# A gated delta-rule layer with a routed FFN: the first unit's decays by way of memory, and both halves' decay tables in a row

### Which function is being tuned?

```python
# x: (4, 256, 256); H = 16 heads, DK = DV = 128, 8 decay groups of 16 key rows; E = 32 experts, 8 taken
mod = silu(c) @ wmod                      # six rows per batch: sa, ca, ga, sb, cb, gb
ga, gb = sign * max(abs, 0.25)            # the "gate rows"
h = layernorm(x) * (1 + ca) + sa
q, k, v = silu(causal_conv4(h @ Wq | Wk | Wv))     # q, k normalized per head
g = -exp(A_log) * softplus(h @ Wf1 @ Wf2 + dt_bias)      # log decay per head and group
beta = sigmoid(h @ Wb)
for t in range(256):                      # per batch and head, S is 128 x 128
    S = S * exp(g[t])[:, None]
    S = S + outer(k[t], beta[t] * (v[t] - k[t] @ S))
    o[t] = q[t] @ S
y = rmsnorm(o * silu(h @ Wg + bg)) * norm_w
x = x + ga * (y @ Wo)
h = layernorm(x) * (1 + cb) + sb
x = x + gb * (shared_ffn(h) + routed_experts(h))
```

### Which lines change?

Unit 0's tables go through memory as those of the other units do: `lev` is stored in four pairs of levels, and each pair is loaded back with `load_decay` once it is stored. The gate rows are stored to memory behind the loop. On VectorE `softplus(1)` follows `softplus(0)`; on TensorE and ScalarE the sums and tables of both halves stand in a row at the beginning, ahead of the matmuls and the exponential for beta, and ScalarE has its exponentials of both halves ahead of unit 0's SiLU. The PSUM banks are dealt out anew for that, and the waits follow.

```diff
-            TABLES = ((pM2, (pW[:, 0:HALF], pW[:, HALF:], pM1, pM3)), (pM3, (pA, pM3)))
+            TABLES = ((pM2, (pW[:, 0:HALF], pW[:, HALF:], pM2, pM3)), (pM1, (pA, pM1)))
...
# SP
-                    for lv in range(LEVELS):
-                        sp.wait_ge(s_lev, 4 if lv < 4 else 8)
-                        rows = lev[0:NG, lv, 0:TU].unsqueeze(1).to_broadcast([NG, GC, TU])
-                        sp.dma_start(dec[:, lv, :], rows).then_inc(s_dec[lv], 16)
-                    for k in range(2):
-                        sp.dma_start(decay_dram[0:P, 4 * k:4 * k + 4, :], lev[:, 4 * k:4 * k + 4, 0:TU])\
-                          .then_inc(s_stored[k], 16)
-                    sp.wait_ge(s_mod, 2)
-                    for k, r in enumerate((4, 10)):
-                        for c in range(DC):
-                            sp.dma_start(gate_dram[k, :, c * P:(c + 1) * P].rearrange("b p -> p b"), modT[:, r + c, :],
-                                         allow_slow_non_contiguous=True).then_inc(s_gates, 16)
-                    for k in range(2):
-                        sp.wait_ge(s_stored[k], 16)
+                    def store_levels(k):
+                        sp.dma_start(decay_dram[0:P, 2 * k:2 * k + 2, :], lev[:, 2 * k:2 * k + 2, 0:TU])\
+                          .then_inc(s_stored[k % 2], 16)
+
+                    def load_levels(k):
+                        sp.wait_ge(s_stored[k % 2], 16 * (k // 2 + 1))
+                        for lv in (2 * k, 2 * k + 1):
+                            load_decay(first, lv)
+
+                    sp.wait_ge(s_lev, 4)
+                    store_levels(0)
+                    store_levels(1)
+                    load_levels(0)
+                    sp.wait_ge(s_lev, 8)
+                    store_levels(2)
+                    load_levels(1)
+                    store_levels(3)
+                    load_levels(2)
+                    load_levels(3)
...
# SP, behind the loop and the loads of gate_w, fc1, up and down
+                    sp.wait_ge(s_mod, 2)
+                    for k, r in enumerate((4, 10)):
+                        for c in range(DC):
+                            sp.dma_start(gate_dram[k, :, c * P:(c + 1) * P].rearrange("b p -> p b"), modT[:, r + c, :],
+                                         allow_slow_non_contiguous=True).then_inc(s_gates, 16)
                     sp.wait_ge(s_gates, 64)
...
# ACT, first(a)
                         level_tables(0, TABLES[0])
+                        level_tables(1, TABLES[1])
+                        act.wait_ge(s_gp, 5)
+                        act.activation(beta.rearrange("p f h n -> p f n h"),
+                                       pM3[:, 0:NB * H].rearrange("p (f n h) -> p f n h", f=2, n=NU),
+                                       ACT.Exp, scale=-1.0).then_inc(s_exp1, 1)
                         silu_k(a)
                         square_k(a)
                         silu_q(a)
                         square_q(a)
                         tap_v(a)
-                        level_tables(1, TABLES[1])
                         silu_v(a)
...
# DVE: behind softplus(0) and the copy of modT
+                    softplus(1)
...
# DVE, first(a)
                         gate_rows()
                         write_strengths()
-                        softplus(1)
                         scale(a, 0)
...
# PE, products(b, lv)
                         if lv == 0 and b[0] is None and b[1] == 0:
-                            pe.wait_ge(s_lev, LEVELS)
+                            pe.wait_ge(s_lev, 2 * LEVELS)
...
# PE
                     modulation(range(4, 12), pM3)
+                    pe.wait_ge(s_set, 1)
+                    pe.wait_ge(s_sums, 16)
+                    pe.wait_ge(s_modc, 2)
+                    level_sums(0, *TABLES[0])
+                    level_sums(1, *TABLES[1])
                     pe.wait_ge(s_wb, 48)
...
-                                    last = pe.matmul(pM1[lane(p), to:to + H], hT[:, c, t0:t0 + 64], wb[:, c, :],
+                                    last = pe.matmul(pM3[lane(p), to:to + H], hT[:, c, t0:t0 + 64], wb[:, c, :],
                                                      start=c == 0, stop=c == DC - 1)
                     last.then_inc(s_gp, 1)
-                    pe.wait_ge(s_set, 1)
-                    pe.wait_ge(s_sums, 16)
-                    pe.wait_ge(s_exp1, 9)
-                    pe.wait_ge(s_modc, 2)
-                    level_sums(0, *TABLES[0])
                     for i in range(-3, 0):
-                        if i == -1:
-                            level_sums(1, *TABLES[1])
                         body(*units(i))
```

More of the change, by code:

```diff
@@ L482, in body @@
                             sp.dma_start(decay_dram[P:2 * P, :, :], lev[:, :, TU:]).then_inc(s_stored[0], 16)
-                            sp.wait_ge(s_stored[0], 32)
+                            sp.wait_ge(s_stored[0], 48)
                     def units(i):
@@ L597, in _ @@
                     act.mul(nega[:, :], nega[:, :], -1.0).then_inc(s_exp1, 1)
[L598 to L601, removed]
                     def level_tables(hf, banks):
```

### Where does the old version spend its time?

How to read it: one execution, slowest core, us unless ns; L and a number is a source line. 1 busy time by engine, 2 the same in 40 slices (tenths; PEclk the granted TensorE clock), 3 DMA queues, 4 the chain that set the end, 5 groups by cost and what they waited for, 6 DMA issues and landing times. The chain is left out here.

```text
span 1074.9 us, 55579 instructions
## 1 busy us (share of the span) xinstructions
PE 965.5 (90%) x21864; PEld 610.2 (57%) x21864; DVE 808.1 (75%) x2136; ACT 633.7 (59%) x1944; POOL 333.1 (31%) x369
## 2 busy tenths in 40 slices
PE   6850479999999999999999999999999874999997
PEld 4520246666666666666666666666666553544446
DVE  4720468898998888899898899988888735577672
ACT  2530257777777777777777776777777550432230
POOL 2010024444543444354344445334444501000000
PEclk9775689999999999999999999999999885999999
DMA  5155344444333444433443443334443230055551
GB/s 170 23 71 69 50 156 116 123 126 122 117 103 118 118 127 127 120 111 105 119 120 122 132 123 103 112 115 123 129 128 107 88 103 20 19 196 190 189 172 40
DMA packets 100657, 121.57 MB, mean 113 GB/s; under 512 B 28528, under 2 KB 60656, under 8 KB 100496
## 3 DMA queue, kind: packets, MB, share of 16 engines
q1 hardware_dynamic: 100624, 121.10, 38.6%
HBM read 113.59 MB, written 5.38 MB: 111 GB/s over the span
## 5 line engine op out<-in xcount | busy, mean ns | idle before, releaser
L527 POOL TENSOR_TENSOR KQ<-dec,Q 128x256 f32<-128x256 f32 x256 | 221.9, 882 | 518.1 <-ACT Q L647 212.1
L1234 PE MATMUL pX<-hT,wh 128*128 (+1 forms) x512 | 251.8, 615 | 1.0 <-DVE Vr L926 1.0
L976 DVE TENSOR_TENSOR KQ<-dec,K 128x512 f32<-128x512 f32 (+1 forms) x256 | 180.9, 717 | 7.7 <-DMA dec<-lev 3.8
L1234 PEld LDWEIGHTS pX<-hT,wh 128*128 128x128 f32 x512 | 90.1, 196 | 71.9 <-issue 71.8
L705 ACT COPY M<-pM 128x128 f32<-128x128 f32 x128 | 34.1, 266 | 155.4 <-PE pM L1367 155.2
L926 DVE SCALAR_TENSOR_TENSOR Kr<-pX,cw,Kr 128x510 f32<-128x510 f32 (+2 forms) x96 | 71.0, 739 | 54.0 <-ACT Kr L621 52.7
L1386 PE MATMUL pM<-M,XT 32*32 32x32 f32 x4096 | 58.3, 194 | 50.6 <-ACT M L705 50.6
L1367 PEld LDWEIGHTS pM<-X,A 32*32 32x32 f32 x4096 | 44.3, 107 | 77.8 <-issue 74.0
L1386 PEld LDWEIGHTS pM<-M,XT 32*32 32x32 f32 x4096 | 44.1, 107 | 61.6 <-issue 56.2
L926 DVE SCALAR_TENSOR_TENSOR Vr<-pX,cw,Vr 128x510 f32<-128x510 f32 (+2 forms) x96 | 71.2, 741 | 3.8 <-ACT Vr L633 0.5
L926 DVE SCALAR_TENSOR_TENSOR Qr<-pX,cw,Qr 128x510 f32<-128x510 f32 (+2 forms) x96 | 70.7, 737 | 3.8
(11 more groups left out here) (228 smaller groups left out, 2003.3 us busy)
## 6 DMA issues: line engine op xcount, KB each, us to landing
dec<-decay_dram SPq DMA_DIRECT2D x248, 256.0 KB
wh<-Wh_dram SPq DMA_DIRECT2D x128, 128.0 KB, 4.0
cwb<-route_dram SPq DMA_DIRECT2D x32, 512.0 KB, 4.0
wo<-Wo_dram SPq DMA_DIRECT2D x32, 128.0 KB
w<-w_dram SPq DMA_DIRECT2D x64, 64.0 KB, 2.0
dec<-lev SPq DMA_DIRECT2D x8, 256.0 KB
decay_dram<-lev SPq DMA_DIRECT2D x2, 1024.0 KB, 29.5
decay_dram<-lev SPq DMA_DIRECT2D x1, 2048.0 KB, 14.4
```

Of the source, the lines that this page charges most:

```text
L527: pool.tensor_tensor(later(KQ[:, lv, 1, :], s), later(dec[:, lv, :], s), later(Q[:, :], s), ALU.mult).then_inc(s_qscaled, 1)
L976: dve.tensor_tensor(to, f, of, ALU.mult).then_inc(s_scaled, 1)
L1234: last = pe.matmul(ps, wh[:, w, c, :], columns_of(u, c), start=c == 0, stop=c == DC - 1)
```

### How fast was the old version?

| | |
|---|---|
| time, median of 3 runs | 1079.29 us (1075.99 to 1081.34) |
| profiled execution: its own time / its span | 1076.83 us / 1074.9 us |
| busy: PE, DVE, ACT, POOL | 965.5 (90%), 808.1 (75%), 633.7 (59%), 333.1 us (31%) |
| PE in 40 slices (tenths) | `6850479999999999999999999999999874999997` |
| DMA in 40 slices (tenths) | `5155344444333444433443443334443230055551` |

### What happened to the run time?

New time over old: 0.9544, so faster.

The kernel after takes 1030.15 us (median of 4 runs, 1025.5 to 1031.11) against 1078.14 us before (4 runs, 1075.99 to 1081.34): a ratio of 0.9544 with a 95% interval of 0.9505 to 0.9583, 48.0 us faster. The profiled execution has a span of 1029.1 us, against 1074.9.

What follows compares the result with a forecast made beforehand. The prediction took the kernel, where the change acts, to be bound by the SP queue and not by an engine. It summed 1079.3 - 48 + 1 to about 1032 us, range 1019 to 1045.

Steps and rivals of the forecast that it cites:

- the DMA queue is the bound: At unit 0's beginning, SP's queue and not an engine limits the kernel; TensorE stands idle for 49.95 us until 120.32 us.
- the gain where it acts: At the beginning, matmuls resumed at 120.32 us before should follow at 70 to 74 us: a gain of 46 to 50 us.
- the level-1 products: Unit 0's level-1 products on TensorE, begun at 68.03 us before, were expected at 66 to 71 us.
- The unit's K: Unit 0's K and Q were to be delayed by about 10 us by the second half's sums.
- the last level of unit 0's decays: Two rounds of two stores, each followed by loads, were to put unit 0's last level at 62 to 69 us.
- unit 1's taps: On SP's queue, unit 1's taps were to be issued near 60 to 65 us and not after 110 us.
- A 512 KB store: In unit 0's route through memory, such a store should need 4 to 6 us, as 2048 KB landed in 14.4 us.
- The gate rows: 16.79 us of issue at the beginning; at the loop's end mostly hidden behind the last units, charged 1 to 2 us.
- The sum: Whole kernel: 1079.3 - 48 + 1 = about 1032 us.

### Why was the prediction right, and what it had wrong on the way?

**The main cause.** Before, TensorE stood still from about 70.4 to 120.3 us at the beginning, since ScalarE waited 48.5 us for the 2 KB of unit 1's convolution taps, and these stood in the one DMA queue behind unit 0's decay broadcasts, the stores of the decay tables, the gate rows and SP's wait for the stores to land: SP issued them at 110.97 us, and at 57.16 us in the kernel after. The route of the decays through memory is most of the cure: alone it made the kernel 39.9 us faster (1073.95 to 1034.06 us) and cut the stall from 49.95 to 8.50 us. Moving the gate rows alone behind the loop gave 22.5 us (14 to 28 us by the interval) and left 25.6 us of stall. Both together, with the engines in their old order, gave 43.4 us and left 1.4 us of stall, so the new order of the engines is not what removed it. The two gains don't add up, because both shorten the same wait. The whole change gave 48.0 us in the first measurement and 48.9 us in the repetition.

**Why the broadcasts were slow.** A broadcast straight from SBUF reads eight partitions and fills 128. While they were issued (43.5 to 72 us), the DMA engines moved 49 GB/s on average, and GpSimd saw one level land every 5.2 us (starts at 56.09, 61.25, 66.44 us). The same 256 KB read back from memory as eight rows went at about 200 GB/s: in the kernel after, 201 GB/s while only such loads were under way (51 to 56.5 us), and in a version with one store and eight loads in a row, levels landed 1.3 us apart (GpSimd's starts 62.97, 64.31, 65.64, 66.98 us). The DMA engines were busy to a similar share in both, 43.9% in the broadcasts and 52.5% in the loads, so idle engines don't explain it: the same busy time moved far fewer bytes in the broadcasts.

The Trainium skill, page "SBUF — State Buffer", section "Door 1: The DMA port swizzle (why `[64,N]` ≈ `[32,N]`)", states that a DMA's rate depends on how many of the SBUF's ports its partitions reach, and its table puts partitions 0 to 7 on two of them; it measured 27.6 GB/s for one port.
**That the DMA queue is the bound was right; the gain where it acts was put too low.** It was forecast that the matmuls held up until 120.32 us would follow at 70 to 74 us, a gain of 46 to 50 us. They start at 67.22 us, 53.1 us earlier, and the level-1 products, forecast for 66 to 71 us, at 64.74 us. The unit's K came 7.5 us later than before (55.66 against 48.18 us), where about 10 us had been charged, so the moved sums and tables cost less than was thought. With the old order of the engines the matmuls start at 73.18 us: the new order is worth 6 us at that point, and in the time no difference can be told.

**That the last level of unit 0's decays would be there through memory at 62 to 69 us came out at the early end or before it.** GpSimd started on the last level at 63.0 us without waiting for a load, so it was there by then at the latest, and unit 1's taps were issued at 57.16 us, where 60 to 65 us was forecast. A 512 KB store was sized at 4 to 6 us from a 2 MB one of 14.4 us, and landed in 5.2 us. The row behind the estimate was of a store that shared the DMA engines with loads, though: with nothing beside it a 2 MB store was through in 7.35 us, so the size came right from a row that didn't fit the case. The landing times of these stores depended on the traffic around them, not on their size alone.

**The gate rows were mis-sized, in both places.** The prediction counted them as 16.79 us of issue ahead of the taps, and charged 1 to 2 us for them behind the loop. Their issue was no fixed cost: 16.79 us when it came behind two stores still under way, 2.10 us behind the stores and loads by pairs with the engines in the old order, 3.95 us at the end of the loop. And they cost more than issue: with them behind the stores, these landed in 29.5 us, without them in 16.4 us. That makes them worth 22.5 us in the kernel before. Taps that were issued behind them were held up, too: with the decays through memory and the engines in the old order, the taps landed in 14.8 us (median of the first three) behind the gate rows and in 5.2 us without them, though SP issued the first only 1.1 us later. Once the decays go through memory, this costs little in time: put back in the whole change, behind the loads of unit 0's decays, the gate rows made ScalarE wait 10.3 us for the taps and held the matmuls up until 72.55 us, yet the kernel took 1027.76 us, no slower than the whole change beyond the intervals. At the end of the loop the trace shows no cost of them: the gates were asked for 23 us before the FFN's first operation, which waited for the block's end and not for them.

**The sum came out, in part by luck.** The sum was 48 us of gain less 1 us for the gate rows, and the medians gave 48.0 us. In the profiled executions, though, 53.1 us were gained where the matmuls resume, more than forecast, 50.8 us by unit 0's first solve (144.62 to 93.83 us), and 45.8 us at the end. Of the 50.8 us about 2 us were lost again in the middle (757.9 against 755.9 us) and 3 us in the FFN, where a granted clock of 0.62 and not 0.88 in the first 15 us of matmuls went with 177.3 and not 174.3 us. Other versions show both: 0.89 with 173.6 us where the engines kept the old order, 0.63 with 177.4 us where only the gate rows were put back, 0.89 with 174.4 us where the whole change had one store in place of four. So this loss follows the clock; that the change brings it about isn't shown. None of these losses was in the forecast; the gain at the beginning was some 5 us larger than the 48 us forecast, and the two misses have opposite signs. The middle part, from the solve to the FFN, took 749.9 to 758.1 us in the profiled executions of versions whose loop is the same; what makes that difference stays open, and so does where the 2.3 us between the resumption and that solve went.

### What carries over to other kernels?

In a queue that issues in order, look for the small transfer that an engine waits for, and read what stands ahead of it: here 2 KB of taps came behind 4 MB of tables and the scattered gate rows. A broadcast from a few SBUF partitions can be slower than a store of the whole table to memory and a load from there: time both. Rows written element by element held up the stores ahead of them and the taps behind them here, so they belong where nothing waits for the queue. Before adding the gains of two changes, ask whether they shorten the same wait; here 39.9 and 22.5 us made 43.4.

### What did the runs show of the hardware?

- Eight SBUF partitions broadcast to 128 by DMA moved at 49 GB/s; eight rows of memory broadcast the same way, with the same sizes, came at about 200 GB/s. The busy share of the DMA engines was 43.9% and 52.5%.
- A 2 MB store took 13.8 to 16.3 us beside loads, and 7.35 us with the queue to itself.
- Four transfers of 512 single elements each (2 KB) took from 2.10 to 16.79 us to issue, depending on what was in flight, and two 1 MB stores ahead of them landed in 29.5 us in place of 16.4. Transfers of 2 KB behind them landed in 14.8 us (median) in place of 5.2.
